# Merging two powers, moving the sends by a step, destinations in PSUM, and reordering the early table, in a fused convolution mixer and mixture-of-experts kernel

## The diff under test

One row of `ve` and `rstd` now holds the variances of the second layer norm of pair p (columns 0 and 1) and those of the first layer norm of pair p + 3 (columns 2 and 3), so one power on GpSimd, behind the first product of an odd step, serves both. The sends of head h stand at step h + 6 where they stood at h + 5. The float destinations `destf` lie in PSUM. Of the early table, `left` and `tile_expert` are made by ScalarE, the other parts stand ahead of `choose`, and the count is read from the ranks in PSUM.

```diff
-        ve1 = sb("ve1", [P, 4])
-        rstd1 = sb("rstd1", [P, 4])
+        ve = sb("ve", [P, 2, 4])
+        rstd = sb("rstd", [P, 2, 4])
...
-        destf = sb("destf", [P, 2, TOPK])
+        destf = rank_ps[:, 7 * E:7 * E + 2 * TOPK].rearrange("p (a k) -> p a k", a=2)
...
-        TABLE_A_ROWS, TABLE_A_STEPS, TABLE_L_STEPS, TABLE_STEPS = 7, 9, 6, 12
+        TABLE_A_ROWS, TABLE_A_STEPS, TABLE_L_STEPS, TABLE_STEPS = 6, 7, 6, 12
...
+        def first_col(h):
+            return h // 2 % 2, 2 + h % 2
+        def second_row(p):
+            return (p + 3) % 2
...
+            def powers(p):
+                r = second_row(p)
+                a = 0 if is_pair(p) else 2
+                b = 4 if is_pair(p + 3) else 2
+                if is_pair(p):
+                    pool.wait_ge(s_ve2, p + 1)
+                    after(pool, s_nmr2, 2 * p)
+                    after(pool, s_rowA, 2 * p)
+                if is_pair(p + 3):
+                    pool.wait_ge(s_ve1, 2 * (p + 4) - FIRST)
+                    normalised(pool, 2 * p + 3)
+                pool.tensor_tensor(rstd[:, r, a:b], ve[:, r, a:b], neg_half[:, a:b], ALU.pow).then_inc(s_pow, 1)
...
-            def rstd2_of(p):
-                pool.wait_ge(s_ve2, p + 1)
-                after(pool, s_nmr2, 2 * p)
-                after(pool, s_rowA, 2 * p)
-                pool.tensor_tensor(rstd2[:, :], ve2[:, :], neg_half[:, :], ALU.pow).then_inc(s_rstd2, 1)
...
             for t in range(H):
-                if t % 2 == 1 and is_pair((t - 3) // 2):
-                    rstd2_of((t - 3) // 2)
                 if t + 1 < H:
                     products(t + 1, 0)
-                    if t % 2 == 1 and t + 4 < H:
-                        rstd_of(t + 3, 2)
+                if t % 2 == 1:
+                    powers((t - 3) // 2)
+                if t + 1 < H:
                     products(t + 1, 1)
                 if t + 1 < H:
                     skip_in(t + 1)
-                if 5 <= t < H - 1:
-                    send(t - 5)
+                if t >= 6:
+                    send(t - 6)
...
+                    if t == 2 * EARLY_PAIR + 6:
+                        act.wait_ge(s_taba, 1)
+                        act.activation(left[:, :], full_s[:, :], ACT.Copy, bias=float(CAP),
+                                       scale=-float(P)).then_inc(s_left, 1)
                     if is_pair((t - 2) // 2):
                         var2((t - 2) // 2)
...
+                    if t == 2 * EARLY_PAIR + 9:
+                        act.wait_ge(s_taba, TABLE_A_STEPS)
+                        act.activation(tile_expert[:, 0:EARLY], eid[:, 0:EARLY], ACT.Copy).then_inc(s_expert, 1)
...
-                link(dve.tensor_scalar(left[:, :], full_s[:, :], -float(P), float(CAP), ALU.mult, ALU.add))
...
+                dve.wait_ge(s_left, 1)
                 link(dve.tensor_tensor(psn, pst, left[:, :].unsqueeze(1).to_broadcast([1, K, E]), ALU.mult))
...
-                link(dve.tensor_scalar(tile_expert[:, 0:K], eid[:, 0:K], float(E - 1), None, ALU.min))
...
-                if t % 2 == 0 and is_pair((t - 4) // 2):
-                    choose((t - 4) // 2)
                 if t == 2 * EARLY_PAIR + 6:
                     table_full(early_link)
...
                     table_early(early_link)
                     assert done_early[0] == TABLE_A_STEPS
+                if t % 2 == 0 and is_pair((t - 4) // 2):
+                    choose((t - 4) // 2)
...
                     if t == 2 * EARLY_PAIR + 5:
-                        dve.wait_ge(s_next, EARLY_PAIR + 1)
-                        dve.tensor_tensor(cnt_a[:, :], after_pair(EARLY_PAIR)[0:1, :], region[0:1, :],
+                        dve.tensor_tensor(cnt_a[:, :], ranks(EARLY_PAIR)[0:1, 2, :], region[0:1, :],
                                           ALU.subtract).then_inc(s_setup, 1)
```

More of the change, by code:

```diff
@@ L92, in xattn_ffn_kernel @@
         filler = sb("filler", [P, ROW])
-        neg_half = sb("neg_half", [P, 2])
+        neg_half = sb("neg_half", [P, 4])
         wg = sb("wg", [P, LB, E])
@@ L109, in xattn_ffn_kernel @@
         mv2 = sb("mv2", [P, 4, 2])
-        ve2 = sb("ve2", [P, 2])
         nm2 = sb("nm2", [P, 2])
-        rstd2 = sb("rstd2", [P, 2])
         nmr2 = sb("nmr2", [P, 2, 1])
@@ L216, in xattn_ffn_kernel @@
         s_sum1, s_nm1, s_ssq1, s_ve1 = sem("s_sum1"), sem("s_nm1"), sem("s_ssq1"), sem("s_ve1")
-        s_rstd1, s_nmr1 = sem("s_rstd1"), sem("s_nmr1")
-        s_xhat0, s_xhat = sem("s_xhat0"), sem("s_xhat")
+        s_rstd1, s_pow, s_nmr1, s_xhat = sem("s_rstd1"), sem("s_pow"), sem("s_nmr1"), sem("s_xhat")
+        s_xhat0 = sem("s_xhat0")
         s_table = sem("s_table")
@@ L225, in xattn_ffn_kernel @@
         s_xn, s_st2, s_mv2 = sem("s_xn"), sem("s_st2"), sem("s_mv2")
-        s_ve2, s_nm2, s_rstd2, s_nmr2 = sem("s_ve2"), sem("s_nm2"), sem("s_rstd2"), sem("s_nmr2")
+        s_ve2, s_nm2, s_nmr2 = sem("s_ve2"), sem("s_nm2"), sem("s_nmr2")
         s_xst = sems("s_xst", 4)
@@ L238, in xattn_ffn_kernel @@
         s_taba = sem("s_taba")
+        s_left, s_expert = sem("s_left"), sem("s_expert")
         s_tabl = sem("s_tabl")
@@ L439, in rstd_of @@
             def rstd_of(h, n):
[L441 to L447, removed]
-                                   ALU.pow).then_inc(s_rstd1, n)
+                r, c = first_col(h)
+                pool.wait_ge(s_first, 2 * (h + n))
+                pool.tensor_tensor(rstd[:, r, c:c + n], ve[:, r, c:c + n], neg_half[:, 0:n],
+                                   ALU.pow).then_inc(s_rstd1, n)
+            def powers(p):
[10 more added lines that the diff above has]
+                pool.tensor_tensor(rstd[:, r, a:b], ve[:, r, a:b], neg_half[:, a:b], ALU.pow).then_inc(s_pow, 1)
             def products(h, m):
@@ L517, in add @@
                     compute_op=ALU.add).then_inc(s_add[q], 16)
-            rstd2_of(PAIRS - 1)
+            powers(PAIRS - 1)
             for h in range(H - 6, H):
@@ L532, in stats @@
                 landed(act, s_x, h)
-                after(act, s_rstd1, h - 3)
+                after(act, s_pow, h // 2 - 3)
                 act.activation(junk[:, :], xr[:, h % RING, :], ACT.Copy, accum_out=sum1[:, a, :]).then_inc(s_sum1, 1)
@@ L540, in stats @@
                 act.wait_ge(s_ssq1, h - FIRST + 1)
-                act.activation(ve1[:, a:a + 1], ssq1[:, a, :], ACT.Copy, bias=LN_EPS, scale=1.0 / L).then_inc(s_ve1, 1)
+                r, c = first_col(h)
+                act.activation(ve[:, r, c:c + 1], ssq1[:, a, :], ACT.Copy, bias=LN_EPS, scale=1.0 / L).then_inc(s_ve1, 1)
             def normalise(h):
                 a = h % 4
+                r, c = first_col(h)
                 if h < FIRST:
                     act.wait_ge(s_first, 2 * (h + 1))
-                act.wait_ge(s_rstd1, h + 1)
-                act.activation(nmr1[:, h % 2, :], nm1[:, a, :], ACT.Copy, scale=rstd1[:, a:a + 1]).then_inc(s_nmr1, 1)
+                    act.wait_ge(s_rstd1, h + 1)
+                else:
+                    act.wait_ge(s_pow, h // 2 - 1)
+                act.activation(nmr1[:, h % 2, :], nm1[:, a, :], ACT.Copy, scale=rstd[:, r, c:c + 1]).then_inc(s_nmr1, 1)
                 act.wait_ge(s_nmr1, h)
@@ L552, in normalise @@
                 act.activation(xhat[:, h % XH, :], xr[:, h % RING, :], ACT.Identity, bias=nmr1[:, h % 2, :],
-                               scale=rstd1[:, a:a + 1]).then_inc(s_xhat, 1)
+                               scale=rstd[:, r, c:c + 1]).then_inc(s_xhat, 1)
             def take_vc(h):
@@ L569, in var2 @@
                 act.wait_ge(s_mv2, 2 * p + 2)
-                after(act, s_rstd2, p)
-                act.activation(ve2[:, :], mv2[:, a:a + 2, 1], ACT.Copy, bias=LN_EPS).then_inc(s_ve2, 1)
+                after(act, s_pow, p + 1)
+                act.activation(ve[:, second_row(p), 0:2], mv2[:, a:a + 2, 1], ACT.Copy, bias=LN_EPS).then_inc(s_ve2, 1)
                 act.activation(nm2[:, :], mv2[:, a:a + 2, 0], ACT.Copy, scale=-1.0).then_inc(s_nm2, 1)
@@ L576, in make_rows @@
                 act.wait_ge(s_nm2, p + 1)
-                act.wait_ge(s_rstd2, p + 1)
+                act.wait_ge(s_pow, p + 3 - 1)
                 for a in range(2):
-                    act.activation(nmr2[:, a, :], nm2[:, a:a + 1], ACT.Copy, scale=rstd2[:, a:a + 1]).then_inc(s_nmr2, 1)
+                    act.activation(nmr2[:, a, :], nm2[:, a:a + 1], ACT.Copy, scale=rstd[:, second_row(p), a:a + 1]).then_inc(s_nmr2, 1)
                 for a in range(2):
@@ L585, in make_rows @@
                     act.activation(rows[:, h % SLOTS, 0, 0:L], xn[:, h % 4, :], ACT.Identity, bias=nmr2[:, a, :],
-                                   scale=rstd2[:, a:a + 1]).then_inc(s_rowA, 1)
+                                   scale=rstd[:, second_row(p), a:a + 1]).then_inc(s_rowA, 1)
             def copy_rows(p):
@@ L622, in _ @@
             act.wait_ge(s_table, 1)
-            act.activation(junk[:, 0:2], neg_half[:, :], ACT.Exp).then_inc(s_table, 1)
```

(10 more changed lines are left out.)

## The computation

```python
# x, ctx: (16, 128, 256); k: (16, 256), fside: (128,); 8 heads' rows; E=8 experts, top 2
def xattn(v, k, bias, x1, x2):                # v = layernorm(x), x1 = x2 = ctx
    kv = vr[:, :, :, None, :] * x2r[:, :, None, :, :]
    y = irfft(rfft(kv, 512) * rfft(k, 512))[..., :256]      # causal convolution
    y = y + kv * skip
    return einsum('bhijl,bhil->bhjl', y, x1r)
x = x + xattn(layernorm(x), k, fside, ctx, ctx)
def ffn(x):
    probs = softmax(30 * tanh(x @ w_gate / 30))
    _, idx = top_k(probs, 2)
    weights = probs * one_hot(idx, 8).sum(-2)
    return sum_e((silu(x @ w1[e]) * (x @ w3[e])) @ w2[e] * weights[:, e])
x = x + ffn(layernorm(x))
```

## Baseline

| | |
|---|---|
| time, median of 3 (lowest, highest) | 359.34 us (358.36, 359.94) |
| the profiled execution: its time, its span | 360.73 us, 359.0 us |
| busy share of the span: PE, DVE, ACT, POOL | 91%, 61%, 40%, 49% |
| 90 to 100 us: busy of 10 us, PE, DVE, ACT, POOL | 9.03, 9.61, 6.34, 9.48 |
| granted TensorE clock, 60 to 70, 70 to 80, 80 to 90 us | 1.00, 0.83, 1.00 |
| granted TensorE clock, 100 to 110, 110 to 120, 120 to 130 us | 0.97, 0.86, 1.00 |
| the cast of the destinations (L847), 55 to 145 us | seven, mean 341 ns |
| GpSimd's power of the first layer norm (L447), 55 to 145 us | three, mean 690 ns |
| GpSimd's power of the second layer norm (L472), 55 to 145 us | six, mean 720 ns |

### Profiler output for the unedited kernel

The page is one execution under the profiler, slowest core; times in us unless marked ns, Lnnn a source line. Parts: engine busy times, 40 slices in busy tenths (PEclk is TensorE's granted clock), DMA queues, the critical chain, the costliest instruction groups (busy, mean ns, idle before and its releaser), DMA issues.

```text
span 359.0 us, 6360 instructions
## 1 busy us (share of the span) xinstructions
PE 328.4 (91%) x1463; PEld 231.6 (65%) x1464; DVE 217.6 (61%) x523; ACT 142.6 (40%) x382; POOL 176.9 (49%) x157
## 2 busy tenths in 40 slices
PE   1998999989889999997899999999999999999980
PEld 0444545545445545475788888888888888888860
DVE  4689899989998998674778432442343234323420
ACT  3363866656561435457553232223223222322220
POOL 5366986988979763744322332231333223322331
PEclk9999999989998999999999999999999999999995
DMA  5789967767772212464133323323332323223000
GB/s 164 204 273 363 322 216 228 244 212 194 240 235 87 74 46 82 151 155 74 29 61 59 46 46 59 55 32 57 54 59 32 56 49 53 36 49 59 3 2 0
DMA packets 37896, 39.99 MB, mean 111 GB/s; under 512 B 5360, under 2 KB 32752, under 8 KB 37872
## 3 DMA queue, kind: packets, MB, share of 16 engines
q1 hardware_dynamic: 29712, 30.36, 27.7%
q0 software_dynamic: 7152, 8.43, 13.9%
q10 hardware_dynamic: 1008, 0.92, 0.9%
HBM read 26.14 MB, written 16.56 MB: 119 GB/s over the span
## 4 chain that ended last, share of the span: by engine, by line
PE 61%; DVE 17%; issue 10%; DMA 5%; POOL 2%; ACT 2%; SPq 1%; POOLq 1%; DVEq 0%; ACTq 0%
PE conv_ps L1202 27%; PE gate_ps L1249 8%; PE rank_ps L1249 8%; DVE z L774 8%; PE conv_ps L1081 6%; PE mix_ps L1238 4%; DMA xr<-in_x_dram 3%; DVE mixT L780 2%; PE vc_ps L1129 2%; POOL regions L479 2%; DVE mix_ps L802 1%; PE conv_ps L1180 1%; DVE xn L790 1%; PE gate_ps L1107 1%; DMA regions<-rows,dest 1%
## 5 line engine op out<-in xcount | busy, mean ns | idle before, releaser
L514 POOL DMA_INDIRECT out_dram<-ys,idx x39 | 61.7, 1583 | 135.6 <-ACT ys L695 97.0
L1081 PE MATMUL conv_ps<-kv,toep 128*128 128x512 f32 x192 | 92.5, 627 | 2.3 <-DVE kv L923 2.3
L996 DVE COPY gT<-mix_ps 128x512 f32<-128x512 f32 x35 | 24.2, 691 | 92.6 <-PE mix_ps L1238 92.6
L1202 PE MATMUL conv_ps<-W13h,xTh 128*128 (+1 forms) x140 | 63.8, 456 | 1.4 <-DVE xTl L981 1.4
L1081 PEld LDWEIGHTS conv_ps<-kv,toep 128*128 128x128 f32 x192 | 36.4, 199 | 39.9 <-issue 36.7
L456 POOL TENSOR_TENSOR kv<-vcT 128x1024 f32<-128x1024 f32 x30 | 58.1, 1953 | 2.0 <-ACT vcT L558 1.6
L1202 PE MATMUL conv_ps<-W13h,xTl 128*128 (+1 forms) x140 | 55.2, 394 | 0.0
L1202 PE MATMUL conv_ps<-W13l,xTh 128*128 (+1 forms) x140 | 55.0, 393 | 0.0
L774 DVE TENSOR_TENSOR z<-conv_ps,vcT 128x1024 f32<-128x1024 f32 x32 | 38.9, 1217 | 5.0 <-PE conv_ps L1081 5.0
L780 DVE TENSOR_REDUCE mixT<-z 128x128 f32<-128x1024 f32 x32 | 39.0, 1220 | 1.1
L479 POOL DMA_INDIRECT regions<-rows,dest x32 | 31.7, 990 | 15.3 <-DVE dest L847 7.9
(11 more groups left out here) (174 smaller groups left out, 449.4 us busy)
## 6 DMA issues: line engine op xcount, KB each, us to landing
W<-in_L_ffn_w_dram SPq DMA_DIRECT2D x24, 512.0 KB, 6.3
xin<-regions SPq DMA_DIRECT2D x39, 129.0 KB, 2.5
kpad<-in_L_xattn_k_dram SPq DMA_DIRECT2D x16, 128.0 KB, 3.3
toep<-kpad SPq DMA_DIRECT2D x16, 128.0 KB, 2.8
out_dram<-xn SPq DMA_DIRECT2D x16, 128.0 KB, 3.0
xr<-in_x_dram SPq DMA_DIRECT2D x14, 128.0 KB, 3.9
cr<-in_ctx_dram SPq DMA_DIRECT2D x14, 128.0 KB, 4.3
regions<-filler SPq DMA_DIRECT2D x12, 129.0 KB, 3.2
```

Source lines behind the costliest of these rows:

```text
L514: pool.indirect_dma_start(out=out_rows, out_offset=bass.IndirectOffsetOnAxis(ap=idx[q4][:, :], axis=0), in_=ys[q][:, :], in_offset=None, b ...
L996: dve.tensor_copy(gT[:, q].rearrange("p m t -> p (m t)"), g).then_inc(s_gT, 1)
L1081: mm = pe.matmul(conv_ps[m][:, c * 512:(c + 1) * 512], toep[:, h % 3, (m - n) * P:(m - n + 1) * P], kv[:, h % 2, n].rearrange("p b j i -> ...
L1202: mm = pe.matmul(bank, x_part[:, r, m, :], w_part, start=(m == 0 and w_part is high and x_part is xTh), stop=(m == LB - 1 and x_part is xTl))
```

## Timing with the edit

Run time went down by 0.83%.

| | before | after |
|---|---|---|
| median, us (lowest, highest; 4 runs each) | 359.64 (358.36, 360.27) | 356.69 (356.63, 357.21) |
| ratio, 95% interval | | 0.9917 (0.9891 to 0.9944) |
| profiled execution: time, span, us | 360.73, 359.0 | 356.70, 354.9 |
| granted TensorE clock, 70 to 80 and 110 to 120 us | 0.83, 0.86 | 1.00, 1.00 |

What follows compares the result with a forecast made beforehand. VectorE was taken to set the pace in the mixing stage, to about 138 us. 2.6 + 0.2 us certain enough and up to 2.2 more, taken as 3.8 us, gave 355.5 us, range 353.4 to 358.2.

Steps and rivals of the forecast that it cites:

- the cast at step 7: Cast of the destinations on VectorE, 1.38 us, held until GpSimd's product ends; a source in PSUM takes about 1.1 us off.
- the clock of step 8: Convolution half after TensorE's idle 1.03 us, 5.25 us against 3.55 earlier; about 1.5 us more if the clock stays up.
- the two table operations of step 11: past and past_n on VectorE, 0.81 and 0.65 us beside GpSimd; GpSimd's products moving earlier may free them, 0 to 1.1 us.
- the clock of step 12: VectorE waits 0.86 us for a convolution at low clock; GpSimd's products moving earlier may free it, 0 to 0.9 us.
- an operation less: Early table: the two steps given to ScalarE save about 0.2 us each; the sum counts 0.2 as certain enough.
- the later sends: GpSimd's sends no longer wait for destinations, its products move earlier; may free table operations (0 to 1.1 us), clock (0 to 0.9).
- one power less a pair: GpSimd saves 0.69 us a pair, its products move earlier; may free table operations (0 to 1.1 us), clock (0 to 0.9).
- 2.6 us as certain: Step 7 cast with its source in PSUM, about 1.1 us, and the convolution half behind it, about 1.5 us.
- The strongest rival: Second norm's power behind a 1.94 us product, rows later, TensorE stalls, two clock falls, no gain: 362 us; slower 0.07.

## Looking back

### Why the total came out near the forecast, and where a step of it failed

**The main cause.** The kernel became faster because no small VectorE operation is held for long by GpSimd any more in the mixing stage, where VectorE sets the pace. Held means that the operation starts and ends only when an operation of GpSimd ends. In the profiled execution of the kernel before, three were: the cast of the destinations (1.38 us), past (0.81) and past_n (0.65), where 0.15 to 0.18 us are enough. That is 2.3 us; TensorE idled behind them, its granted clock fell from 1.00 to 0.50 (2.4 to 1.2 GHz) twice, each time in the convolution half that followed, and VectorE then waited for that half, 1.42 and 0.86 us. After the change none of the three is held and the clock stays at 1.00 from 20 to 160 us. In the profiled runs this, with about 0.2 us from the shorter table, is 5.0 us of lead gained from step 7 to step 12; 0.8 us of it cover a worse start, and 4.1 us of the span remain. The clock is not the whole gain: in 36 further executions of the kernel before, the nine with a mean granted clock of 0.990 or more took 357.99 to 360.14 us (median 359.41), where the changed kernel, at 0.990 to 0.994, took 356.63 to 357.21.

**The places and what they cost were right.** The prediction named the cast at step 7, the clock of step 8, the two table operations of step 11 and the clock of step 12. It put them at 1.1, 1.5, 0 to 1.1, and 0 to 0.9 us with 0.2 for an operation less; the traces show 1.2, 1.5, 1.1 and 1.1. The time was forecast at 355.5 us (353.4 to 358.2) and is 356.69. The forecast took 3.8 us; the medians differ by 2.95, the profiled spans by 4.1. For the two table operations one of its reasons holds: the later sends. With these alone past and past_n took 0.15 and 0.18 us, and in the changed kernel GpSimd waits 0.3 us for destinations between 30 and 140 us where it waited 7.6. The other reason, one power less a pair, was sized at 0.69 us; the merged power of four columns takes 1.03 us on average, the two of two columns 0.71 and 0.69, so it saves about 0.4 us.

**The step that failed: which part earns what.** The prediction booked 2.6 us as certain to the source in PSUM, and took the later sends and the merged power as a help. With only the destinations in PSUM the kernel took 360.51 us, ratio 0.9992 (0.9966 to 1.0018): no gain is seen. The cast was free and the clock stayed up, but VectorE came earlier to the count of the table, which met GpSimd's product and was held 1.96 us in its turn. That gave back 1.8 of the 2.7 us gained; why the median shows none of the rest is open, as that trace also came to step 7 1.95 us later than the one before, by steps that the edit leaves alone. With only the sends a step later the kernel took 364.15 us, 0.9% slower: the cast of step 5 was held 1.67 us and tile_expert 4.28. A saving in one step shifts the two engines against each other, and the next operation that can be held meets the next product. So the 2.6 us came out right partly by luck: at step 7 of the changed kernel GpSimd is at its sends, and with the destinations back in SBUF the cast there took 0.17 us all the same. What PSUM prevents in the changed kernel are the casts of steps 5 and 13, held 1.67 and 4.26 us without it, of which the prediction had no term.

**Three parts are needed together.** Of the change, each of three parts taken back gave the gain up: the destinations in SBUF again, 365.28 us (casts held 1.67 and 4.26 us); the table as before, 361.67 us (held 2.55 and 1.74 us); GpSimd's part as before, 359.71 us (held 2.41 us). PSUM takes the cast and the count out of reach, ScalarE takes left and tile_expert, and the later sends with the table ahead of the choice put what is left beside GpSimd's sends and not its products: upto, a step of the early table, ends at 92.91 us and the next product starts at 94.04. Only the merged power did no visible work: with two powers a pair again the kernel took 357.25 us, ratio 0.9894 (0.9841 to 0.9948), where the whole change has 0.9917 (0.9891 to 0.9944).

**What holds them.** Each held operation ends within 0.1 us of the end of a product or another tensor operation of GpSimd, most plainly the cast of the kernel before: it ends at 71.48, the product at 71.44. With its source in PSUM the same cast took 0.16 us in all runs, also where a product was under way: at 72.05 us with the destinations in PSUM alone, and at 56.37 us in the changed kernel, where the same cast from SBUF took 1.67 us. Casts, scans, scalar operations and operations of two SBUF tensors were held; the operations with a PSUM operand were not (z runs at 1.22 us throughout), nor were reductions and the batch-norm statistics, which read SBUF alone (0.19 us at 69.88 and 0.43 us at 68.22 in the kernel before, both begun beside a product). This is what the Trainium skill says in "SBUF — State Buffer", section "SBUF: two separate sides": VectorE and GpSimd share a pair of ports as "an exclusive lock, not a bandwidth split", taken by an operation of GpSimd, or by one of VectorE in a two-port mode or with two SBUF inputs (the latter only against one of GpSimd that reads SBUF), and the other engine waits for the whole instruction. The 1.38 us, and the 0.16 from PSUM, agree; the holds of 4.26 and 4.28 us lasted longer than any one instruction of GpSimd.

**The other side.** The strongest rival was that the second norm's rows would come later behind a product and TensorE would stall at their transposes and lose its clock. In the changed kernel it waits 2.0 us for rows once, at 41.4 us, and no more from 55 us on. The clock did not fall, and the wait is not the merge's: with two powers a pair it is 1.45 us, with PSUM alone, which has two powers as well, 1.8, and in the kernel before 0.6; with the merged power and the table as before it is 0.78. What makes the start of one execution differ from another's was not settled.

### What to carry to other kernels

Where VectorE sets the pace beside a busy GpSimd, list its small operations that touch SBUF alone (reductions and batch-norm statistics were not held here) and look at the longest of each, not at the mean: here seven casts averaged 341 ns because one took 1.38 us. Freeing one of them can be worth nothing, since the time it gives brings the next one beside GpSimd's next long operation; take them all out (a source in PSUM, another engine, a place beside GpSimd's DMA issues), and only then count the gain. Count the TensorE clock with it: one operation held 1.2 us too long cost another 1.5 us in the convolution behind it.

### What the runs showed of the hardware

- A VectorE operation can be held through several GpSimd operations in a row. tile_expert took 4.28 us through the end of a power and two products of 1.95 us each; a cast took 4.26 us through the last 0.3 us of a send and two products. In other places the hold ended between two products: the cast at 55.99 us, in the run with the sends later, after 1.67 us.
- A hold can run on into an operation of GpSimd that starts after the held one. With the table as before, upto started at 92.59 us, inside a send that ended at 93.12, and ended at 95.14, with a product that had started only at 93.14.
- A send was seen to hold an operation too, for some 0.2 us near its end. In the changed kernel full_s, a step of the early table, starts inside a send (91.76 to 92.75 us), takes 0.38 us where 0.13 was its shortest, and ends at 92.72; past and past_n, inside the send from 99.78 to 100.83, took 0.15 and 0.18 us:

```profile
92.34 0.38 DVE L879 TENSOR_SCALAR full_s<-cnt_a 1x8 int32<-1x8 int32 x1
92.75 0.16 DVE L880 TENSOR_TENSOR_SCAN upto<-one_row,full_s 1x8 f32<-1x8 f32 x1
```

- The same idle time of TensorE lowered the clock in one run and not in another. With the sends later and with the destinations back in SBUF it idled 1.53 us ahead of the transpose of step 6; the twelve convolution records behind it took 7.01 us in the first and 5.40 in the second (granted clock from 60 to 70 us: 0.83 and 1.00):

```profile
60.09 0.44 PE L1091 MATMUL mix_ps<-ident,mixT 128*128 128x128 f32 x2 [1.53 <-DVE mixT L780]
60.36 1.04 PE L1107 MATMUL gate_ps<-wg,xT 128*128 128x8 f32 x8
61.26 7.01 PE L1081 MATMUL conv_ps<-kv,toep 128*128 128x512 f32 x12
```

```profile
60.22 0.44 PE L1111 MATMUL mix_ps<-ident,mixT 128*128 128x128 f32 x2 [1.53 <-DVE mixT L801]
60.49 0.96 PE L1127 MATMUL gate_ps<-wg,xT 128*128 128x8 f32 x8
61.30 5.40 PE L1101 MATMUL conv_ps<-kv,toep 128*128 128x512 f32 x12
```

  In the changed kernel an idle time of 2.02 us up to 41.4 us left the clock at 1.00, and in the kernel before one of 1.03 us up to 73.9 us was followed by 0.50. So a single gap's price can't be read from its length alone.
